# Expert tiles that scatter weighted rows to token order, with unrolled fetches and reordered first transfers

### Which function is being tuned?

```python
def _L0_ffn_ref(x, router_w, router_b, fc1_w, fc1_b, fc2_w, fc2_b):
    ...
    topk_val, topk_idx = jax.lax.top_k(logits, TOP_K)          # TOP_K = 2
    weights = jax.nn.softmax(topk_val, axis=-1)
    ...
    h = jnp.einsum('btd,efd->btef', x, fc1_w) + fc1_b
    h1, h2 = jnp.split(h, 2, axis=-1)
    a = jax.nn.silu(h1) * h2
    y = jnp.einsum('bteh,edh->bted', a, fc2_w) + fc2_b
    out = jnp.einsum('bted,bte->btd', y, cw)
...
def _L1_ffn_ref(...):
    ...
    h = _layernorm(x + o, ln1_g, ln1_b)
    t = h.reshape(b * s, d)
    probs = jax.nn.softmax(t @ gate_W + gate_b, axis=-1)
    idx = jnp.argmax(probs, axis=-1)
    gw = jnp.max(probs, axis=-1)
    hid = jax.nn.gelu(jnp.einsum('nd,edf->enf', t, W1) + b1[:, None, :])
    out_all = jnp.einsum('enf,efd->end', hid, W2) + b2[:, None, :]
    ...
    out = out * gw[:, None]
```

### What was edited?

Rows carry their weight and their place, and expert tiles write where the results are wanted.

- A row now takes its weight and its token number along. In the first expert layer it has 130 floats instead of 128; in the second 258, of which the first 128 are the token's own row for the residual.
- VectorE multiplies each tile by the weights (in the second layer it also adds the residual), and GpSimd scatters the 128 rows of a tile to token order: in the first layer into an internal tensor, in the second into the output. Padding rows go to spare rows behind it.
- The gathers after both expert phases, the last additions and the last stores are gone. Attention gets its result rows by two plain transfers a group from SyncE, and VectorE adds each in one operation.
- SyncE fetches the weights and the rows of every tile, unrolled, without range checks; rows are fetched three tiles behind the weights.
- The weights of routing are made group by group (a sigmoid in the first layer, exponentials in attention's loop), no more in one piece behind the phase.
- The patch weights come in three parts with a semaphore each, the token constants right behind the first; the second group of patches waits until the middle part of the first has landed; the other constants are waited for one group later. The first phase is unrolled on all engines.

```diff
+ROW = 2 * D + 2
+R_W, R_ID = 2 * D, 2 * D + 1
...
+            sp.wait_ge(x_in[0][1], 16)
             emit(1)
...
+                        if i == 0:
+                            pe.wait_ge(w_in[k], per)
                         pe.wait_ge(x_in[par][k], per * use)
...
-            steps(pe, emit, P1_FIRST, P1_INNER, P1_LAST)
+            steps(pe, emit, P1_LAST)
...
+                    act.activation(rowbuf[:, bass.ts(g, T), R_W], gap[:, :], ACT.Sigmoid)
+                    act.activation(second[:, g % 2, :, D], gap[:, :], ACT.Sigmoid, scale=-1.0).then_inc(q["weight_ready"], 1)
...
+                    act.activation(xf_all[:, bass.ts(g, T), :], xf[:, :, :], ACT.Copy)
+                    after(act, s_second[g % 2], 16 * T * (g // 2))
+                    last = act.activation(second[:, g % 2, :, 0:D], xf[:, :, :], ACT.Copy)
...
+                if layer:
+                    row = rowbuf[:, t, :]
+                else:
+                    row = second[:, g % 2, t - g * T, :] if k else rowbuf[:, t, D:ROW]
+                pool.indirect_dma_start(out=d[f"slots{layer}"],
                                         out_offset=bass.IndirectOffsetOnAxis(ap=slot[:, k, t:t + 1], axis=0),
-                                        in_=xf_all[:, t, :], in_offset=None).then_inc(s_scattered, 16)
+                                        in_=row, in_offset=None)\
+                    .then_inc(s_second[g % 2] if k else s_scattered, 16)
...
             def expert_of(eng, t):
-            return eng.value_load(tile_expert[0:1, bass.ds(t, 1)], min_val=0, max_val=E - 1)
+            return eng.value_load(tile_expert[0:1, bass.ds(t, 1)])
...
+            def fetch(t):
                 e = expert_of(sp, t)
+                after(sp, ex["hid_ready"], t + base - RING + 1)
+                sp.dma_start(up_w[:, t % RING, :], up[bass.ds(e, 1)].squeeze(0)).then_inc(tile_in[t % RING], 16)
+
+            def fetch_rows(t):
+                row = sp.value_load(tile_row[0:1, t:t + 1])
+                after(sp, ex["out_ready"], t + base - RING + 1)
+                sp.dma_start(rows_in[:, t % RING, ROW - width:ROW], d[f"slots{layer}"][bass.ds(row, ET), :])\
+                    .then_inc(rows_at[t % RING], 16)
 
             sp.wait_ge(s_tiles, layer + 1)
             for t in range(RING):
-                fetch(t, t)
...
+                fetch(t)
+            sp.wait_ge(s_scattered, 16 * NT * (layer + 1))
+            for k in range(2):
+                sp.wait_ge(s_second[k], 16 * T * G // 2)
+            sp.wait_ge(s_tails, 16 * E * (layer + 1))
+            for t in range(RING - LAG):
+                fetch_rows(t)
+            for t in range(RING, N + LAG):
+                fetch_rows(t - LAG)
+                if t < N:
+                    fetch(t)
 
         def experts_gpsimd(pool, layer):
             base = NE[0] * layer
+            for t in range(NE[layer]):
+                r = t % RING
+                pool.wait_ge(ex["out_ready"], t + base + 1)
+                pool.indirect_dma_start(out=d["out"] if layer else d["results0"],
+                                        out_offset=bass.IndirectOffsetOnAxis(
+                                            ap=row_of[:, r:r + 1], axis=0),
+                                        in_=rows_out[:, r, :], in_offset=None).then_inc(tile_out[r], 16)
...
+                    dve.tensor_tensor(row_of[:, r:r + 1], rows_in[:, r, R_ID:R_ID + 1], dump[:, layer, r:r + 1], ALU.min)
                     dve.tensor_tensor(rows_out[:, r, :], ps[:, 4 + r % 2, 0:D],
-                                      bias2[:, bass.ds(expert_of(dve, t), 1), :].squeeze(1), ALU.add).then_inc(q["out_ready"], 1)
+                                      bias2[:, bass.ds(expert_of(dve, t), 1), :].squeeze(1), ALU.add).then_inc(q["sum_ready"], 1)
+                    dve.wait_ge(q["sum_ready"], t + (base + 1))
+                    weight = rows_in[:, r, R_W:R_W + 1]
+                    if layer == 0:
+                        ins = dve.tensor_scalar(rows_out[:, r, :], rows_out[:, r, :], weight, None, ALU.mult)
+                    else:
+                        ins = dve.scalar_tensor_tensor(out=rows_out[:, r, :], in0=rows_out[:, r, :], scalar=weight,
+                                                       in1=rows_in[:, r, 0:D], op0=ALU.mult, op1=ALU.add)
+                    ins.then_inc(q["out_ready"], 1)
...
-        def last_gpsimd(pool):
-            all_results(pool, 1)
-            for g in range(G):
-                for t in range(g * T, (g + 1) * T):
-                    gather(pool, 1, got_all[:, t, :], result_slot[:, 0, t:t + 1], rows_at[g])
...
-                for t in range(T):
-                    ht = h_tok[:, g * T + t, :]
-                    last = dve.scalar_tensor_tensor(out=ht, in0=got[:, g % 2, k, t, :],
-                                                    scalar=weight[:, k, g * T + t:g * T + t + 1], in1=ht,
-                                                    op0=ALU.mult, op1=ALU.add)
-                last.then_inc(q["combined"], 1)
+                ht = h_tok[:, bass.ts(g, T), :]
+                dve.tensor_tensor(ht, ht, got[:, g % 2, k, :, :], ALU.add).then_inc(q["combined"], 1)
...
+        def attention_sync(sp):
+            for g in range(G):
+                after(sp, at_["combined"], 2 * g - 2)
+                for k in range(2):
+                    first = (k * G + g) * GT
+                    sp.dma_start(got[:, g % 2, k, :, :], d["results0"][first:first + GT, :].rearrange("(t p) d -> p t d", p=TP))\
+                        .then_inc(got_in[g % 2], 16)
...
-            act.dma_start(wp[:, 0:KF, :], d["wp"]).then_inc(s_patch_w, 16)
-            act.dma_start(wp[0:KR, KF, :], d["wpr"]).then_inc(s_patch_w, 16)
+            for k, (a, b) in enumerate(PARTS):
+                act.dma_start(wp[:, a:b, :], d["wp"][:, a:b, :]).then_inc(w_in[k], 16)
+                if k == 0:
+                    act.dma_start(cols[:, :], d["cols"]).then_inc(s_first, 16)
+                    act.dma_start(posT[:, :], d["posT"]).then_inc(s_first, 16)
+            act.dma_start(wp[0:KR, KF, :], d["wpr"]).then_inc(w_in[2], 16)
```

More of the change, by code:

```diff
@@ L45 @@
 UNITS = (2, 4)
-PACK = 2
-RING = 4 * PACK
+RING = 8
+LAG = 3
 HALF = GI // 2 * S
 CAP = B * S + ET
+ROW = 2 * D + 2
+R_W, R_ID = 2 * D, 2 * D + 1
 CHOOSE = (12, 6)
@@ L90, in build_program @@
         ps = ctx.enter_context(nc.psum_tensor("ps", [128, 8, 512], F32))
-        h_tok = sb("h_tok", [TP, NT, D])
-        xf_all = sb("xf_all", [TP, NT, D])
+        rowbuf = sb("rowbuf", [TP, NT, ROW])
+        h_tok, xf_all = rowbuf[:, :, 0:D], rowbuf[:, :, D:2 * D]
+        second = sb("second", [TP, 2, T, D + 2])
+        row_ids = sb("row_ids", [TP, 2, NT])
+        dump = sb("dump", [ET, 2, RING])
+        row_of = sb("row_of", [ET, RING], I32)
+        gap = sb("gap", [TP, T])
         mats = sb("mats", [D, NMAT, D])
@@ L171, in build_program @@
         cls_rden, at = carve(at, D, (2,))
+        peak, at = carve(at, D, (2, 2, 4))
+        rden, at = carve(at, D, (4, 2))
+        o_tok, at = carve(at, D, (2, D))
+        gaps, at = carve(at, TP, (T, E))
+        odds, at = carve(at, TP, (T, E))
+        total, at = carve(at, TP, (T,))
         got, at = carve(at, TP, (2, 2, T, D))
@@ L238, in feat_tile @@
             return ps[:, bank + k, (t - 3 * k) * TP:(t - 3 * k + 1) * TP]
-        s_patch_w = sem("patch_weights_loaded")
+        w_in = [sem(f"patch_weights_loaded{k}") for k in range(len(PARTS))]
+        s_first = sem("token_constants_loaded")
         s_in = sem("constants_loaded")
@@ L245, in build_program @@
         s_regions = sem("regions_empty_again")
-        s_zero = sem("zeros_ready")
+        s_second = [sem(f"second_rows_scattered{k}") for k in range(2)]
         s_tails = sem("tails_written")
@@ L268, in build_program @@
         load(regions[:, :], d["regions"])
+        load(row_ids[:, :, :], d["row_ids"])
+        load(tails[:, :, :], d["tails"])
+        load(dump[:, :, :], d["dump"])
         x_in = [[sem(f"x_in{p}{k}") for k in range(len(PARTS))] for p in range(2)]
@@ L331, in build_program, with steps @@
         rs = [{n: sem(f"route{k}_{n}") for n in ("step", "chose", "ranked", "settled")} for k in range(2)]
-        s_gap = sem("logit_gaps_ready")
-        s_exp = sem("exponentials_ready")
         s_tiles = sem("expert_tiles_ready")
[L339 to L347, removed]
+        def steps(eng, emit, last):
+            for i in range(last):
                 emit(i, i % 2)
@@ L480, in emit @@
                 if has(i, 1, G + 1):
+                    if isinstance(i, int) and i == 1:
+                        pe.wait_ge(s_in, 16 * len(loads))
                     project(i - 1)
@@ L504, in emit @@
                     act.activation(h_tok[:, bass.ts(g, T), :], tok_psum(2), ACT.Copy).then_inc(q["h_saved"], 1)
+                if has(i, 4, G + 4):
+                    g = i - 4
+                    act.wait_ge(q["gap_ready"], g + 1)
```

(109 more changed lines are left out.)

98 lines of the change are left out of this document (32 added, 66 removed).

### Where does the old version spend its time?

The page is one execution under the profiler, slowest core; times in us unless marked ns, Lnnn a source line. Parts: engine busy times, 40 slices in busy tenths (PEclk is TensorE's granted clock), DMA queues, the critical chain, the costliest instruction groups (busy, mean ns, idle before and its releaser), DMA issues. The chain is left out here.

```text
span 1008.2 us, 23502 instructions
## 1 busy us (share of the span) xinstructions
PE 718.6 (71%) x7296; PEld 535.0 (53%) x7297; DVE 574.7 (57%) x1989; ACT 374.7 (37%) x1010; POOL 459.4 (46%) x526
## 2 busy tenths in 40 slices
PE   5799988864106999905888988898888852699500
PEld 2355554443106999903565665666666642699400
DVE  0169778987632555534676766678888655122122
ACT  0022111111103555504667666666655410455300
POOL 0113476666663333157767511213355567322275
PEclk9799998975557999956899999899999965799855
DMA  9844557000017888641101000000000001777132
GB/s 365 316 192 192 202 214 275 17 18 22 26 57 209 243 236 238 196 140 37 35 26 29 26 1 2 2 3 3 3 13 14 13 23 50 202 204 202 37 85 74
DMA packets 56262, 106.87 MB, mean 106 GB/s; under 512 B 10854, under 2 KB 32726, under 8 KB 52846
## 3 DMA queue, kind: packets, MB, share of 16 engines
q1 hardware_dynamic: 41064, 81.80, 24.9%
q0 software_dynamic: 11264, 20.17, 7.0%
q10 hardware_dynamic: 3846, 3.75, 1.1%
HBM read 88.75 MB, written 16.91 MB: 105 GB/s over the span
## 5 line engine op out<-in xcount | busy, mean ns | idle before, releaser
L449 PE MATMUL ps<-arena,wp 128*128 128x512 f32 (+1 forms) x304 | 143.7, 618 | 11.9 <-DMA wp<-in_wpr 11.9
L801 POOL DMA_INDIRECT slots<-xf_all,slot x120 | 128.5, 1071 | 40.4 <-issue 31.5
L313 POOL TENSOR_SCALAR spread<-mv 104x5 f32<-104x5 f32 x40 | 9.9, 247 | 260.0 <-DVE mv L300 259.8
L990 PE MATMUL ps<-arena 128*128 128x128 f32 x896 | 123.1, 282 | 0.2 <-issue 0.2
L961 POOL DMA_DIRECT2D arena<-slots x112 | 60.8, 543 | 128.0 <-PE ps L981 94.9
L990 PEld LDWEIGHTS ps<-arena 128*128 128x128 f32 x896 | 112.8, 198 | 1.0 <-issue 0.4
L449 PEld LDWEIGHTS ps<-arena,wp 128*128 128x128 f32 (+1 forms) x304 | 57.4, 198 | 74.4 <-issue 62.8
L998 PE MATMUL ps<-down_w,arena 128*128 x608 | 93.2, 287 | 1.9 <-DVE arena L1053 0.9
L1074 POOL DMA_INDIRECT arena<-results,slot_now x80 | 79.8, 998 | 28.5 <-issue 21.4
L1063 DVE TENSOR_TENSOR arena<-ps,bias 128x128 f32<-128x128 f32 x112 | 32.7, 292 | 85.6 <-PE ps L998 48.3
L998 PEld LDWEIGHTS ps<-down_w,arena 128*128 128x128 f32 x608 | 76.9, 192 | 7.6 <-issue 4.8
(11 more groups left out here) (202 smaller groups left out, 1477.0 us busy)
## 6 DMA issues: line engine op xcount, KB each, us to landing
arena<-in_xa SPq DMA_DIRECT2D x24, 1536.0 KB, 9.4
arena<-in_up SPq DMA_DIRECT2D x112, 258.0 KB, 3.4
arena<-slots POOLq DMA_DIRECT2D x112, 64.0 KB, 3.2
results<-arena SPq DMA_DIRECT2D x56, 128.0 KB, 3.3
stored_out<-h_tok SPq DMA_DIRECT2D x8, 260.0 KB
down_w<-in_down SPq DMA_DIRECT2D x1, 2048.0 KB, 8.7
slots<-xf_all,slot POOLq DMA_INDIRECT x120
arena<-results,slot_now POOLq DMA_INDIRECT x80
```

Source lines behind the costliest of these rows:

```text
L449: last = pe.matmul(ps[:, par, :], wp[0:rows_n, c, :], xs[0:rows_n, par, c, :], start=(c == 0), stop=(c == KF))
L801: pool.indirect_dma_start(out=d["slots"], out_offset=bass.IndirectOffsetOnAxis(ap=slot[:, k, t:t + 1], axis=0), in_=xf_all[:, t, :], in_of ...
L990: last = pe.matmul(ps[:, bank + r % 2, at * ET:(at + 1) * ET], up_w[:, r, f * D:(f + 1) * D], rowsT[:, r % 2, :], start=True, stop=True)
```

### What were the times without the change?

| what | value |
|---|---|
| median of 3 runs | 1005.11 us (1004.2 to 1007.02) |
| the profiled execution: its time, its span | 1009.84 us, 1008.2 us |
| busy share of TensorE, VectorE, GpSimd, ScalarE | 71%, 57%, 46%, 37% |
| mean granted clock of TensorE | 0.843 |
| bytes moved | 106.87 MB, mean 106 GB/s |

### What did the forecast say?

It took TensorE as full in the first expert stage and idle for 62 us behind the last expert matmuls. Gains of 54 + 11 + 4 less 7 give about 62 us: 943 us, 8 times in 10 between 928 and 962.

### What happened to the run time?

The edit saved 4.8% of the run time.

In four runs the changed kernel took 958.84 us (median; 950.64 to 962.14) against 1006.07 us of the kernel before in the same job: a ratio of 0.9519, 95% interval 0.947 to 0.9568, or 47 us less. A second job gave 951.36 us against 1009.84 us, ratio 0.9462 (0.9395 to 0.9529). Some runs lie in a slower state of the chip, which the medians count and the ratios leave out, so a ratio is not the quotient of the medians beside it. The traced execution is one of the shorter ones, with a span of 948.9 us.

What follows compares the result with a forecast made beforehand.

Steps and rivals of the forecast that it cites:

- The tail: Behind the last expert matmuls: 62 us of TensorE idle during gathers and additions shrinks to an estimated 7 us, minus 54 us.
- The middle: Between first expert stage and attention: two plain transfers a group replace ten gathers, two additions replace ten operations, minus 10 to 12 us.
- The next two groups of attention: Attention's groups after the first: a little more gain as they stop being fed by gathers, no figure given.
- The start: Before the first patch matmul: weights loaded in parts release TensorE some 4 us earlier than 11.95 us.
- The expert tiles: Both expert stages: added VectorE and GpSimd work still fits, but margins are thin, DMA busy and rows longer; 5 us charged.
- the 2 us: Routing: wider scatters and more waits, charged at 2 us.
- The tile of 1.5 us: First expert stage: time a tile takes, from 877 matmul pieces, 12 a tile, in 110 us.
- What it blamed instead: Expert tiles: thin margins on VectorE and GpSimd, DMA already 0.82 busy and longer rows, charged at 5 us.
- TensorE is full: First expert stage, 110 us window: TensorE has no idle time left, while VectorE has 60 of 110 us taken.

### Why was the prediction right, and which of its terms was too small?

The prediction was 943 us within 928 to 962; 958.84 us was measured, and the mechanism that it named carries the gain. It forecast 62 us less; the medians are 47 us apart, the traced executions 59. That the traces come so near to 62 is luck: the expert tiles cost 16 us more than was charged, and nearly as much came from stretches that were not in the sum or not at that size (3.6 us in the patch matmuls, 1.2 us in routing, 9.9 us in attention, part of it chance).

**The tail: right.** The prediction said that the 62 us behind the last expert matmul, 40 gathers at 1.29 us and the additions and stores behind them, would shrink to about 7 us. They shrank to 6.2 us. This is the main cause of the outcome: with the last gathers and additions alone taken out of the kernel before, it took 957.21 us instead of 1009.84, ratio 0.9499, most of what the whole change gave beside it in the same job (951.36 us, ratio 0.9462). What is left behind the last tile's matmuls is a minimum, an addition, a multiply-and-add and one scatter, whose row ends at 945.36 us, 3.5 us ahead of the end of the span. The Trainium skill (Perfetto Trace Analysis, DMA Instruction — SWDGE (GPSIMD)) says that the end of such a GpSimd instruction in a profile is the end of descriptor generation and not that of the transfer. The trace agrees: the last packets of GpSimd's queue end at 946.27 us, 0.9 us behind that row. What ends last is the drain instruction at the end of GpSimd's program, at 948.67 us; what it waits for behind the packets is not shown.

**The middle: near in size, with a debit that was not seen.** Eleven us were expected between the first expert stage and attention. From the last expert matmul to attention's first matmul it became 8.0 us less. The plain transfers did land 5.1 us after their issue (445.99 to 451.10 us). But the barrier ahead of attention opened 8.6 us behind the last expert matmul, where it had opened 3.0 us behind it before: GpSimd's last scatter goes out at 439.06 us, and the engines wait for GpSimd until 446.0 us. The scatter's packets end at 440.94 us already; what ends last is the drain instruction that GpSimd's program has ahead of the barrier, at 445.96 us. The next two groups of attention, which the gathers had fed, gave about 6 us more, as the prediction had said without a figure: from the end of VectorE's first normalisation to the end of its third it took 26.7 to 28.6 us in six traces without the gathers (27.6 in the mean) and 32.4 and 34.1 us in two with them.

**The start: right.** Four us were expected from loading the patch weights in parts; the first matmul moved from 11.95 to 8.31 us. A further 3.6 us, from the first patch matmul to the end of the last, was not forecast. The waits of TensorE for VectorE's patch read fall there from 21.1 to 14.6 us, and a second wait for weights, 3.2 us, is new; which part of the change does that was not tried.

**The expert tiles: the step that failed.** The prediction charged 5 us for tiles in which VectorE, GpSimd and DMA have thin margins, and 2 us for routing, 7 in all. From the last routing scatter to the last expert matmul the two phases together took 23 us more than before (247.1 against 224.0 us), and for the most part not for those reasons. Nothing of the 2 us shows in the first routing, whose stretch became 1.2 us shorter. The tile of 1.5 us, by which the prediction weighed the margins, was misread too: it counted 12 matmul pieces a tile, and 72 tiles have 936, so 13. In the kernel before, 877 pieces in 110 us are then 1.63 us a tile. The windows of the whole first stage, before and after, start with TensorE's busy time and its pieces in brackets:

```profile
309.26:431.45 122.19, 119.76 (x936) 112.82 (x936) 63.98 (x215) 64.29 (x216) 37.60 (x69) 0.97 0.81 227
```

```profile
306.42:437.40 130.98, 123.82 (x936) 112.52 (x936) 89.09 (x357) 64.62 (x216) 67.73 (x71) 0.98 0.73 201
```

- *The range checks.* The prediction has no term for them: TensorE and VectorE load the expert's number by the same helper as SyncE, so the change took the range away from them as well. Without the range given at the load, TensorE's program checks a bound at each down matmul (the expert's second matmul, behind the activation; two a tile in the first phase, four in the second). From the wait on, three register instructions stand ahead of the first of them in place of one, and two in place of one ahead of each further one. The first down matmul started 0.43 us behind the operation it waits for, not 0.14. With the range check put back on TensorE and VectorE the lag is 0.14 us again, and the two expert stages fall from 131.0 and 85.1 us to 124.0 and 83.2 us. The kernel's time, 945.69 us, points the same way but is not clear of the spread. The check was put back on both engines; that the gain is TensorE's is read from this lag and from the number of bound checks, which changes on TensorE (304 to 112) and not on VectorE (112).
- *Weights ahead of rows.* Behind each barrier SyncE issues eight weight fetches, 0.8 us apart, before the first rows, which GpSimd had fetched beside them in the kernel before. So the first expert matmul came 17.2 and 13.9 us behind the last routing scatter, not 11.5 and 9.0. With rows and weights by turns it came 9.2 and 8.2 us behind. Part of that is lost again, because the first tiles then wait for transfers (in the first phase 3.7 us in four waits of TensorE for rows, behind the first one): of 13.7 us won there, 6.6 us remain at the end of the stages when this order is the only edit.
- *What it blamed instead.* With VectorE's multiplication left out, the first expert stage took 131.2 us, as with it: 22% less work on VectorE changed nothing there, as long as the register instructions on TensorE stayed. Without them it was not tried.

With both causes removed the kernel took 932.9 us (ratio 0.9258), and the debit fell from 23 to 5 us. That is the size that the prediction had given it; what these 5 us are spent on was not tried.

**What "TensorE is full" was worth.** The prediction read 109.10 us busy of 110 as a full engine. In the same stage the changed kernel shows 38.10 us busy of 40 with 294 matmul pieces, and 39.95 us with 316 pieces once the check is back: 95% busy hid a loss of 7% of the work. The Trainium skill (Perfetto Trace Analysis, Tensor Engine Instruction (MATMUL, LD_WEIGHTS)) says that the end of a TensorE instruction in a profile is estimated and not observed; no run here shows how far the estimate is off. What the traces show is that busy time per piece rises from 126 ns (39.95/316) to 130 ns (38.10/294) with nothing about the pieces changed. The count of pieces in a window is the safer measure.

**The spread of the times.** The traced executions before and after differ by 59.3 us, the medians by 47. Some of the 59 is chance: attention's stretch took 395.6 and 387.2 us in two executions of the same attention program of before, at a granted clock of 0.88 and 0.91, and 384.1 to 390.8 us in six traces of the changed kernel and its variants, all with the same attention program. Of the 9.9 us that the table shows for attention, only the 6 us or so of its second and third group can be put down to the change. What decides between the executions was not tried.

### What carries over to other kernels?

Look for work that stands alone behind the last matmul first: replacing 40 gathers there by scatters inside the tiles was worth 56 us, and nothing else in this change came near it. When a helper shared by engines loses an argument, look at the instruction order of every engine that calls it; a check that is dropped at the load can come back at each use. Two more register instructions between the wait and the matmul raised the lag from 0.14 to 0.43 us and the first stage by 0.10 us a tile; with the bound check ahead of the wait the lag stayed at 0.14 us. And when two kinds of transfer share one queue at the start of a phase, send first what the first instruction waits for.

### What did the runs show of the hardware that was not expected?

- Two more register instructions between a satisfied wait and a matmul on TensorE cost 0.29 us (0.43 against 0.14 us). Over 72 tiles that would be 21 us; the stage became 7.0 us longer, so two thirds of it did not lengthen the stage.
- A barrier behind GpSimd's indirect scatters opens late: the last scatter row ends at 440.03 us and its packets at 440.94 us, but GpSimd's drain ends at 445.96 us, and the engines go on at 446.0 us.
- The scatter of 128 rows of 512 bytes holds GpSimd for 0.97 us, and a routing scatter of 104 rows of 1032 bytes (the changed kernel's second routing) holds it no longer than one of 512 bytes (the kernel before): 0.99 us each.
